# Loading and preparing the first attention items inside the query, key and value stage

**Trace summary.** One profiled execution on the slowest core, in us unless ns is written; L12 is line 12 of the kernel. 1 busy time (PEld: TensorE's weight loads), 2 busy tenths in 40 slices (PEclk: granted clock), 3 DMA queues, 4 the chain that ended last, 5 costly groups with the idle time before them and its releaser, 6 DMA issues. The chain is left out here.

```text
span 2453.9 us, 35302 instructions
## 1 busy us (share of the span) xinstructions
PE 2006.6 (82%) x12554; PEld 1505.7 (61%) x12554; DVE 1730.5 (71%) x2953; ACT 1141.7 (47%) x2260; POOL 621.9 (25%) x816
## 2 busy tenths in 40 slices
PE   4799935555588859995949999999774999999997
PEld 2599924434355538994725555544443888888886
DVE  5577768998667767866868888886365666666664
ACT  2455516434365415434616777777673222222221
POOL 3555510000253313433523454444110000000000
PEclk9899968777699979997958999999886999999998
DMA  3000010000000020003782455542244000000002
GB/s 128 16 1 1 1 54 0 1 0 0 26 5 22 20 83 24 16 1 109 237 184 42 79 90 92 94 79 45 75 146 141 1 18 18 18 18 18 18 1 69
DMA packets 100141, 122.33 MB, mean 50 GB/s; under 512 B 11392, under 2 KB 78720, under 8 KB 99456
## 3 DMA queue, kind: packets, MB, share of 16 engines
q1 hardware_dynamic: 98112, 116.60, 19.2%
q10 hardware_dynamic: 1856, 3.48, 0.4%
HBM read 73.51 MB, written 46.40 MB: 49 GB/s over the span
## 5 line engine op out<-in xcount | busy, mean ns | idle before, releaser
L2275 DVE TENSOR_REDUCE attention_negmax<-attention_psum_a 128x2 f32<-128x1024 f32 (+3 forms) x384 | 349.8, 953 | 68.9 <-PE attention_psum_a L2205 37.0
L2310 ACT ACTIVATE attention_weights<-attention_psum_b 128x512 f32<-128x512 f32 (+3 forms) x768 | 324.4, 494 | 149.9 <-PE attention_psum_b L2225 145.2
L2783 ACT ACTIVATE moe_hf<-moe_psum_hidden 128x512 f32<-128x512 f32 x176 | 105.3, 598 | 331.0 <-PE moe_psum_hidden L114 331.0
L2225 PE MATMUL attention_psum_b<-attention_qT,attention_kT 64*128 64x512 f32 (+3 forms) x768 | 218.2, 415 | 5.2 <-ACT attention_weights L2310 2.8
L2199 PE MATMUL attention_psum_a<-attention_kT,attention_qT 64*128 64x512 f32 (+3 forms) x768 | 179.6, 427 | 34.8 <-DMA attention_mask_halves<-attention_mask_a 22.4
L2225 PEld LDWEIGHTS attention_psum_b<-attention_qT,attention_kT 64*128 64x128 f32 x768 | 116.0, 187 | 104.3 <-ACT attention_weights L2310 94.8
L2240 PE MATMUL attention_psum_pv<-attention_weights,attention_v_in 128*32 128x512 f32 (+3 forms) x1536 | 161.2, 499 | 0.2
L2199 PEld LDWEIGHTS attention_psum_a<-attention_kT,attention_qT 64*128 64x128 f32 x768 | 91.0, 196 | 98.6 <-DVE attention_negmax L2275 59.9
L2159 POOL TENSOR_SCALAR_AFFINE_SELECT attention_weights<-attention_weights 128x512 f32<-128x512 f32 x128 | 81.2, 634 | 132.1 <-ACT attention_weights L2310 130.3
L2139 POOL TENSOR_SCALAR_AFFINE_SELECT attention_qT<-attention_negmax_turned 8x1024 fp32r<-8x1024 f32 x64 | 69.5, 1086 | 148.0 <-DVE attention_negmax_turned L2289 144.8
L2205 PE MATMUL attention_psum_a<-attention_mask_halves,attention_eye_halves 64*128 64x128 bf16 x1024 | 93.2, 233 | 0.0
(11 more groups left out here) (437 smaller groups left out, 6182.0 us busy)
## 6 DMA issues: line engine op xcount, KB each, us to landing
heads_turned<-qkv_parts SPq DMA_DIRECT2D x32, 512.0 KB, 4.4
attention_kT<-heads_turned SPq DMA_DIRECT2D x96, 128.0 KB, 4.7
attention_qT<-heads_turned SPq DMA_DIRECT2D x96, 128.0 KB, 7.5
values<-qkv_values SPq DMA_DIRECT2D x32, 256.0 KB, 2.8
attention_v_in<-values SPq DMA_DIRECT2D x16, 512.0 KB, 6.8
xf_turned<-after_xs SPq DMA_DIRECT2D x32, 256.0 KB, 2.0
moe_xs<-xf_turned SPq DMA_DIRECT2D x8, 1024.0 KB, 6.3
X<-in_x SPq DMA_DIRECT2D x4, 1024.0 KB, 13.1
```

What stands on the lines that cost most here:

```text
L2225: pe.matmul(ring_b[y % 3][:, 0:cols.stop - cols.start], kT[q, k, h // 2, j * P:(j + 1) * P], qT[q, k, h // 2, cols], start=True, stop=True ...
L2275: v.tensor_reduce(nm[:, f, i, 2 * p:2 * p + 2], ring_a[g % 2][:, :, 0:n_cols], AX.X, ALU.max, negate=True)\
L2310: act.activation(pt[:, x % PT, h, lo:HALF], ring_b[y % 3][:, 0:HALF - lo], ACT.Exp).then_inc(b_read.sem, 1)
L2783: act.activation(hf[:, j % 2], hid[u % RING][:], ACT.Gelu).then_inc(act_read.sem, 1)
```

**Old kernel.**

| what | value |
| --- | --- |
| median of 3 runs | 2454.53 us (2453.86 to 2456.74) |
| profiled execution | 2455.71 us, span 2453.9 us |
| PE busy | 2006.6 us (82%) |
| DVE busy | 1730.5 us (71%) |
| ACT busy | 1141.7 us (47%) |
| POOL busy | 621.9 us (25%) |
| mean DMA rate | 50 GB/s |

**Task.**

```python
def _rms(x, w):
    return x * jax.lax.rsqrt(jnp.mean(x * x, axis=-1, keepdims=True) + EPS) * w
B, T, C = x.shape
h = _rms(x, n1_w)
heads = lambda w_: (h @ w_.T).reshape(B, T, HEADS, HD).transpose(0, 2, 1, 3)
q = _rms(heads(wq), qn_w)
k = _rms(heads(wk), kn_w)
v = heads(wv)
scores = jnp.einsum('bhqd,bhkd->bhqk', q, k) * HD ** (-0.5)
causal = jnp.tril(jnp.ones((T, T), bool))
scores = jnp.where(causal[None, None], scores, -jnp.inf)
attn = jax.nn.softmax(scores, axis=-1)
ao = jnp.einsum('bhqk,bhkd->bhqd', attn, v).transpose(0, 2, 1, 3).reshape(B, T, C) @ wo.T
```

**Patch.** The attention operands, the mask and their load semaphores are allocated ahead of the query, key and value stage and live through both stages. In that stage SyncE issues the eight small DMAs of the halves after slot 3, and all 13 loads of items 0, 1 and 2 after slots 15, 23 and 31, each once the stores of batch 0, 1 or 2 have landed. GpSimd makes the mask before its loop and writes the constant rows in slots 4 to 15, one block of 16 x 2048 a slot: six blocks of zeros in `qT`, then six of ones in `kT` (VectorE wrote the ones before). In the attention stage all of this is gone, and SyncE's loads start with item 3.

```diff
+def attention_tensors(nc, mem):
+    def sb(what, shape, dt=F32):
+        return mem.enter_context(nc.sbuf_tensor(f"attention_{what}", shape, dt))
+    T = {"v_in": sb("v_in", [P, BUFS, BT, P]), "kT": sb("kT", [P, BUFS, 2, SEQ], F32R), "qT": sb("qT", [P, BUFS, 2, SEQ], F32R),
+         "mask_a": sb("mask_a", [P, P], BF16), "eye2": sb("eye_halves", [P, 2, P], BF16), "mask2": sb("mask_halves", [P, 2, P], BF16),
+         "halves_in": nc.alloc_semaphore("attention_halves_written")}
...
+def load_heads(sp, D, T, n):
+    k = n % BUFS
+    for to, parts, w in ((T["kT"], K_PARTS, 1), (T["qT"], Q_PARTS, 0)):
+        for part, at in zip(parts, SLOTS):
+            rows = D["QT"][part, n % BATCH, n // BATCH, w * 4 * HD:(w + 1) * 4 * HD].rearrange("(p e d) s -> e d p s", p=2, e=2)
+            for e in range(2):
+                sp.dma_start(to[KEYS * e + at:KEYS * e + at + HD, k].bitcast(F32), rows[e]).then_inc(T["qk_loaded"][k], 16)
+
+def load_values(sp, D, T, n):
+    sp.dma_start(T["v_in"][:, n % BUFS], D["V"][n // BATCH, n % BATCH]).then_inc(T["v_loaded"][n % BUFS], 16)
...
+                def halves():
+                    sp.wait_ge(mask_ready, 2)
+                    for to, of in ((T["eye2"], G["EYEB"]), (T["mask2"], T["mask_a"])):
+                        for s in range(2):
+                            for e in range(2):
+                                part = slice((e ^ s) * KEYS, ((e ^ s) + 1) * KEYS)
+                                sp.dma_start(to[e * KEYS:(e + 1) * KEYS, s, :], of[part, :]).then_inc(T["halves_in"], 16)
+                def first_loads(b):
+                    for s in stored:
+                        sp.wait_ge(s, 32 * (BT // TWO // HL) * (b + 1))
+                    for s in v_stored:
+                        sp.wait_ge(s, 16 * (BT // OUT) * (b + 1))
+                    load_heads(sp, D, T, b)
+                    load_values(sp, D, T, b)
                 for n in range(LAST):
                     if n < TILES:
                         store_values(n)
                     if n % TWO == 1 and n >= 5:
                         store_parts((n - 5) // TWO)
+                    if n == 3:
+                        halves()
+                    if n in (15, 23, 31):
+                        first_loads((n - 15) // BT)
...
+                pool.memset(T["mask_a"][:], 0.0).then_inc(mask_ready, 1)
+                pool.wait_ge(mask_ready, 1)
+                pool.affine_select(out=T["mask_a"][:], in_=T["mask_a"][:], compare_op=ALU.is_ge, fill=-1e30, base=0,
+                                   pattern=[[-1, P]], channel_multiplier=1).then_inc(mask_ready, 1)
+                def fill(x, s):
+                    pool.wait_ge(normed, s + 4)
+                    pool.wait_ge(ms_ready, s)
+                    pool.wait_ge(rr_ready, s - 1)
+                    n, e = x // 2 % BUFS, x % 2
+                    to, value = ((T["qT"], 0.0), (T["kT"], 1.0))[x // (2 * BUFS)]
+                    pool.memset(to[KEYS * e + ROWS:KEYS * e + ROWS + HD, n].bitcast(F32), value).then_inc(filled, 1)
+                    pool.wait_ge(filled, x + 1)
                 for s in range(LAST):
                     if s + 3 < TILES:
                         normalise(s + 3)
...
                     if 0 <= s - 2 < TILES:
                         root_step(s - 2)
+                    if 0 <= s - 4 < 4 * BUFS:
+                        fill(s - 4, s)
...
-                load_qk(0)
-                sp.wait_ge(prepared, 1)
-                for to, of in ((eye2, G["EYEB"]), (mask2, mask_a)):
...
-                load_qk(1)
-                for n in range(2):
-                    load_v(n)
                 for t in range(ITEMS + 2):
-                    if 2 <= t + 1 < ITEMS:
-                        load_qk(t + 1)
+                    if BUFS <= t + 1 < ITEMS:
+                        b_made.done(sp, NB * (t + 2 - BUFS))
+                        load_heads(sp, D, T, t + 1)
...
-                for n in range(BUFS):
-                    clear_rows(n)
-                    clears[0] = n + 1
...
-                for n in range(BUFS):
-                    for e in range(2):
-                        v.memset(kT[KEYS * e + ROWS:KEYS * e + ROWS + HD, n].bitcast(F32), 1.0).then_inc(ones_ready, 1)
...
-            Q = qkv_tensors(nc, own)
...
+            T = attention_tensors(nc, own)
+            with ExitStack() as first:
+                Q = qkv_tensors(nc, first)
...
+                qkv_stage(nc, G, D, Q, T)
+            attention_stage(nc, G, D, T)
```

More of the change, by code:

```diff
@@ L1745, in request_qkv, with qkv_stage @@
     act.dma_start(Q["qkw"][:], D["r_qkw"]).then_inc(Q["small_in"], 16)
-def qkv_stage(nc, G, D, Q):
+SLOTS, ROWS = (0, 16, 48), 32
+Q_PARTS, K_PARTS = (0, 0, 1), (0, 1, 0)
+ITEMS, BUFS = BATCH * QUADS, 3
+def attention_tensors(nc, mem):
[4 more added lines that the diff above has]
+         "halves_in": nc.alloc_semaphore("attention_halves_written")}
+    for w in ("qk_loaded", "v_loaded"):
+        T[w] = [nc.alloc_semaphore(f"attention_{w}{k}") for k in range(BUFS)]
+    return T
+def load_heads(sp, D, T, n):
[7 more added lines that the diff above has]
+    sp.dma_start(T["v_in"][:, n % BUFS], D["V"][n // BATCH, n % BATCH]).then_inc(T["v_loaded"][n % BUFS], 16)
+def qkv_stage(nc, G, D, Q, T):
     QK, HN, OUT, TWO, HL = 4, 4, 4, 2, 4
@@ L1772, in qkv_stage @@
          high_ready, low_ready) = (sem(w) for w in names)
+        mask_ready, filled = sem("mask_ready"), sem("rows_filled")
         v_stored = [sem(f"values_stored{k}") for k in range(OUT)]
@@ L1991, in _, with attention_stage @@
                         low_heads(s - 4)
-def attention_stage(nc, G, D):
-    ITEMS = BATCH * QUADS
+def attention_stage(nc, G, D, T):
     HALF = GC
-    BUFS = 3
     PT = 4
-    SLOTS, ROWS = (0, 16, 48), 32
-    Q_PARTS, K_PARTS = (0, 0, 1), (0, 1, 0)
     a_units = [(i, p, f) for i in range(BT) for p in range(2) for f in range(i * P // HALF + 1)]
@@ L2048, in attention_stage @@
     with stage(nc, "attention") as (sb, ps, sem):
-        v_in = sb("v_in", [P, BUFS, BT, P])
-        kT = sb("kT", [P, BUFS, 2, SEQ], F32R)
-        qT = sb("qT", [P, BUFS, 2, SEQ], F32R)
+        v_in, kT, qT, eye2, mask2 = (T[w] for w in ("v_in", "kT", "qT", "eye2", "mask2"))
+        halves_in, qk_loaded, v_loaded = (T[w] for w in ("halves_in", "qk_loaded", "v_loaded"))
         nm = sb("negmax", [P, 2, BT, 4])
@@ L2055, in attention_stage @@
         ao = sb("attended", [P, 2, HALF])
-        mask_a = sb("mask_a", [P, P], BF16)
-        eye2, mask2 = (sb(w, [P, 2, P], BF16) for w in ("eye_halves", "mask_halves"))
         ring_a = [ps(f"a{i}", [P, 2, HALF]) for i in range(2)]
@@ L2062, in attention_stage @@
         (a_made, a_read, negmax_ready, expanded, rows_cleared, b_made, b_read, masked, pv_made, ao_ready) = (Signal(sem(w)) for w in names)
-        zeroed, prepared, cleared, ones_ready = sem("zeroed"), sem("prepared"), sem("cleared"), sem("ones_ready")
-        halves_in, square_free = sem("halves_written"), sem("square_free")
-        qk_loaded, v_loaded = ([sem(f"{w}{k}") for k in range(BUFS)] for w in ("qk_loaded", "v_loaded"))
+        cleared, square_free = sem("cleared"), sem("square_free")
         stored = [sem(f"stored{f}") for f in range(2)]
@@ L2095, in store @@
                                      ao[32 * h + HD:32 * h + HD + 1, f]).then_inc(stored[f], 16)
-                load_qk(0)
-                sp.wait_ge(prepared, 1)
-                for to, of in ((eye2, G["EYEB"]), (mask2, mask_a)):
[L2100 to L2103, removed]
-                load_qk(1)
-                for n in range(2):
-                    load_v(n)
                 for t in range(ITEMS + 2):
-                    if 2 <= t + 1 < ITEMS:
-                        load_qk(t + 1)
+                    if BUFS <= t + 1 < ITEMS:
+                        b_made.done(sp, NB * (t + 2 - BUFS))
+                        load_heads(sp, D, T, t + 1)
                     if t >= 2:
                         store(t - 2, 1)
-                    if 2 <= t + 1 < ITEMS:
-                        load_v(t + 1)
+                    if BUFS <= t + 1 < ITEMS:
+                        pv_made.done(sp, NV * (t + 2 - BUFS))
+                        load_values(sp, D, T, t + 1)
                     if 0 < t <= ITEMS:
@@ L2122, in _ @@
                     s.open(pool)
[L2123 to L2127, removed]
                 squares, turns, clears = [0], [0], [0]
@@ L2143, in clear_rows @@
                 def clear_rows(n):
-                    done(b_made, pool, NB * (n - BUFS + 1))
+                    b_made.done(pool, NB * (n - BUFS + 1))
                     done(masked, pool, squares[0])
                     for e in range(2):
-                        rows = slice(KEYS * e + ROWS, KEYS * e + ROWS + (HD if n < BUFS else BT))
+                        rows = slice(KEYS * e + ROWS, KEYS * e + ROWS + BT)
                         pool.memset(qT[rows, n % BUFS].bitcast(F32), 0.0).then_inc(rows_cleared.sem, 1)
```

(16 more changed lines are left out.)

**After the run.** Change in run time: +0.43%.

| | before | after |
| --- | --- | --- |
| median of 5 runs each | 2456.70 us (2453.86 to 2460.73) | 2468.83 us (2463.91 to 2472.68) |
| ratio after / before | | 1.0043, 95% interval 1.0028 to 1.0058 |
| profiled execution | 2455.71 us | 2471.07 us |

The kernel became slower by 12.1 us at the medians; the ratio and its interval put it at 6.9 to 14.2 us. Forecast was 2452.5 us and no clear change, with 2465 us as the end of the range. Of the ten runs of the variant with the third item's loads put last, one took 2851.96 us at a granted clock of 0.677 and is left out of that variant's ratio; without it its median is 2460.14 us.

A forecast was written before the change was run, and what follows sets the result against it. The path was taken to run through the first score's wait, then GpSimd's chain and the DMA engines in the stage before. Terms -16 + 7 + 7 = -2 us gave 2452.5 us, range 2442 to 2465.

The forecast's parts named there:

- About 16 us are removed at the first score: At attention's start: with operands, mask and constant rows done earlier, the first score starts at once, removing about 16 us.
- The mask halves: At attention's start: TensorE's first score waits until 1264.05 for them, queued behind twelve operand loads.
- the two costs: In the stage before attention: GpSimd's fills, some 7 us, and DMA loads beside stores, 7 us, both on its path.
- Loading items 1 and 2 early gains nothing more: Inside attention: TensorE's later wait was for VectorE's unchanged reductions, so early loads of these items gain nothing.
- Twelve fills overrun GpSimd's idle time by 0.6 us each, 7 us in all: Slots 4 to 15: 1.84 us fills against 1.26 us idle per tile, about 0.6 us over each, some 7 us.
- the fill's bare 1.84 us: Slots 4 to 15: GpSimd's time per constant-row block, 11.05 / 6, set against 1.26 us idle per tile.
- DMA costs 7 us: Stage before attention, from tile 15: loads and stores exceed 67 us by 10; 7 us taken, at values' ring and last stores.
- the stores' 39 us: Stage before attention, from tile 15 on: the stores want about 39 us of the some 67 us remaining.
- The 3 us taken off for mixing: Stage before attention: loads and stores may mix better than separately, so the 10 us excess was taken as 7.
- The other side: Stage before attention: loads stall values' ring 5 us three times, TensorE's clock drops to 0.50; about 2465 us; slower: chance 0.35.

**Why the prediction was wrong.**

The main cause of the measured 12.1 us: the stage that makes queries, keys and values became 29.5 us longer (124.8 to 154.3 us, from GpSimd's first normalised tile to VectorE's first instruction of attention) for a gain of 15.0 us at the first score. Of the 29.5 us, 18.8 come from the loads, for which the DMA engines had no time left beside the stores, and 10.7 from GpSimd's fills. In the profiled executions 29.5 - 15.0 gives 14.5 us. The experiments split the 29.5 us:

| what was moved into the stage | its length | difference |
| --- | --- | --- |
| nothing (kernel before) | 124.8 us | |
| fills, mask and halves alone | 135.5 us | +10.7 |
| and item 0's loads | 137.6 us | +2.1 |
| and the loads of items 1 and 2 (the change) | 154.3 us | +16.7 |

Each length is from one profile. How far such lengths repeat, one pair shows: writing the fills as halves over twice as many slots took 6.5 us off the changed kernel's stage and 6.3 us off the one with item 0's loads alone.

- **About 16 us are removed at the first score: right.** It now follows 0.4 us after the stage's start in place of 15.4. The mask halves, which the forecast named, were only the last thing waited for: with mask, halves and fills moved and the loads left, the first score still waited 13.8 us. With the two costs reduced (loads of item 0 alone, fills in halves) the kernel took 2444.26 us, ratio 0.9958, faster than before.
- **Loading items 1 and 2 early gains nothing more: right.** With their loads put back into attention the kernel took 2454.25 us, ratio 0.9990, and attention itself 481.1 us against 483.7 of the changed kernel's profile.
- **Twelve fills overrun GpSimd's idle time by 0.6 us each, 7 us in all: right mechanism, term too small.** It measured 10.7 us. I set the fill's bare 1.84 us against the idle time. In the loop a fill holds GpSimd for 2.06 us, with the waits ahead of it and behind it, and the gaps between its other instructions grow a little too, so a slot went from 3.26 to 4.20 us: 0.94 x 12 = 11.3 us.
- **DMA costs 7 us (stores 39 us and loads 38 us exceed the 67 us left by 10, less 3 for better mixing): this step failed.** It measured 2.1 + 16.7 = 18.8 us. The term that was mis-sized is the stores' 39 us, which no row gives: their share of 0.73 over 67 us is 49 us, and 49 + 38 exceeds 67 by 20 us. The 3 us taken off for mixing had no row either, and there was no such gain, as the next view shows.
- **The other side was named, and nearly in size.** I gave 2465 us for stalls of the ring of values in each of three bursts and a fallen clock. There were two stalls, 3.65 and 6.09 us; as large a part, the growth of the wait for the last stores by 9.9 us, this rival left out. The clock fell after the second stall, to a granted 0.66 in 1240 to 1250 us, behind 5 us (1235 to 1240) in which TensorE was busy for 1.73, and one slot there took 4.35 us (mean squares at 1244.09 and 1248.44). No run separates this from the stall. An estimate bounds it: a mean of 0.66 between 1.0 and 0.5 is 6.8 of 10 us at half speed, at most 3.4 us of work lost.

The stretches, in the columns length, busy PE PEld DVE ACT POOL, clock, DMA share, GB/s. First the kernel before, from the point where item 0's loads would go to the end of the stage, and then its loads in attention:

```profile
1181.00:1248.10 67.10, 49.60 (x294) 40.80 (x292) 47.58 (x103) 35.38 (x97) 27.64 (x102) 0.90 0.73 238
1248.10:1300.00 51.90, 27.22 (x172) 14.97 (x174) 41.26 (x44) 1.28 (x1) 15.62 (x12) 0.50 0.74 125
```

Then the kernel after, from item 0's first load to the end of the stage:

```profile
1187.80:1275.40 87.60, 52.35 (x296) 42.99 (x294) 47.70 (x102) 36.36 (x100) 30.70 (x107) 0.84 1.01 252
```

Share times length is the time of the DMA engines: 0.73 x 67.1 + 0.74 x 51.9 = 49 + 38 = 87 us for stores and loads apart, and 1.01 x 87.6 = 88 us for both together. So mixing neither saves nor costs the engines time, and a stage that has to hold all of it lasts about as long as they need. It also says why item 0 alone cost only 2.1 us: its 13 us beside the stores' 49 stay under 67.

The 18.8 us appear in two places (which sum to 19.6): ScalarE's two waits for the ring of values (9.7 us), and the empty time behind the last low part, which grew from 6.2 to 16.1 us. Issuing the third item's thirteen loads behind the last store brought the latter to 9.9 us, so the last stores were held by loads ahead of them in the same queue. The thirteen loads of an item also keep SyncE itself issuing for 7.4 us (1187.85 to 1195.26), in which it issues no store; no run separates that from the full engines.

The DMA view of the changed kernel, 1219 to 1240 us, in 40 slices of 0.5 us (busy tenths, then GB/s), has the second item's loads from 1219.8 on:

```profile
DMA  9999999999999999999999999998999999999999
GB/s 350 334 369 361 349 230 371 234 156 125 148 125 164 164 148 141 125 172 156 156 141 125 172 141 164 141 133 234 374 338 323 282 279 329 374 384 384 374 350 353
```

All engines are busy throughout, but while the stores go they move some 350 GB/s, and while the loads of heads go, each into 16 partitions, 125 to 172. In the kernel before, the loads of heads without stores beside them moved 150 GB/s at a share of 1.08 (1252 to 1264 us). The Trainium skill says in "SBUF — State Buffer", section "Door 1: The DMA port swizzle", that the rate depends on how many of the 16 ports the partitions reach; by its map 16 partitions in a row reach four of them. The trace agrees in direction, with 125 to 172 against 350 GB/s; that page measured 104 GB/s for one transfer into partitions 0 to 15, and the loads here, several at a time into different groups of 16, moved more. No run here changed the number of partitions, so that cause of the low rate is argued and not shown. That the loads run at half the stores' rate or less is measured, and their engine time, 38 us, is all that the sum needs.

Of the fills, the rival was that they disturb VectorE's work instead of taking GpSimd's time. The halved fills write the same bytes and shortened the stage by 6.5 us. VectorE's `qkv_parts` instruction, which reads two operands from SBUF, took 0.73 us where it ran during a fill (1165.18, in the fill of 1163.88 to 1165.68), as before the change (734 ns on average). In the Trainium skill, "SBUF — State Buffer", section "Who interferes with whom", a VectorE instruction with two SBUF inputs contends with a GpSimd instruction that reads SBUF and not with one that only writes it; these durations agree with that.

What stays open: the profiled attention of the changed kernel was 4.5 us longer than before (483.7 against 479.2), with the clock at 0.50 for parts of 1735 to 1750 us. Similar dips near attention's end stand in the profiles of the variants, also in the fastest one (0.50 in 1710 to 1720 us). There is only one profile of the kernel before, without such a dip, so it isn't settled whether the change brings them. The whole profile's 15.4 us add up with it: 14.5 from stage and start, 4.5 from attention, less 2.6 by which the stage began earlier and 1.0 behind attention.

**What to carry to other kernels.**

Work moved from a gap into an earlier stage is free only where that stage has room on the engine that takes it, and room is counted per loop turn, not as a share: GpSimd was busy half of the time and still had 1.1 to 1.3 us a tile for a block that holds it for 2.06. For the DMA engines the count is share times length, and every term of it comes from a row: 49 us of stores leave room for one item's 13 us in 67 us, and not for three items' 38. Move as little as the gap's end needs: one item's loads gave all of the gain at the first score, and the other two items' cost 16.7 us. Transfers that share a queue with stores on which a stage's end waits belong behind them or into the next stage.

**What the hardware showed that I had not expected.**

- An issue can itself be long. A store of values took SyncE 0.36 us to issue as a rule and at most 0.51 before; with the loads in the queue single issues took up to 4.53 us, and what SyncE issues next comes later by as much. That a full queue is the reason is likely, and not shown.
- A fill of 16 x 2048 float32 on GpSimd took 1.80 us and one of 16 x 1024 took 0.95 us, and `qkv_values`, 128 x 2048, was cleared in 1.81 us, eight times the bytes: in these three the time goes with the elements of a partition and not with the number of partitions.
- Full DMA engines say little of the rate: at a mean share of 1.07 they moved from 125 to 384 GB/s (1219 to 1240 us).
- Loads and stores of different rate, run together, took the engines as long as apart: 88 against 87 us of share times length.
